# Order by single tiles, a lag of one block, and two steps moved to ScalarE in a fused two-layer graph kernel

## The chip, the cores and the metric

The kernel runs on the 8 cores of one Trainium2 chip. Each core computes 512 of the 4096 output rows and needs nothing from the others. The metric is the time on the device of the slowest core, in microseconds (us).

## What is computed

Two layers, each behind a layer norm and a relu, each added to its input: a gated graph layer (GRU), then attention over the graph. The adjacency matrix is dense in storage, 4096 x 4096 float32.

```python
def gnn(h, adj, W_msg, b_msg, W_ih, W_hh, b_ih, b_hh):
    agg = adj @ h
    msg = relu(agg @ W_msg.T + b_msg)
    return gru_cell(msg, h, W_ih, W_hh, b_ih, b_hh)

def attend(h, adj, beta):
    norm2 = norm(h, axis=1, keepdims=True)
    cos = beta * (h @ h.T) / (norm2 @ norm2.T + 1e-7)
    return softmax(cos + (1.0 - adj) * -1e9, axis=1) @ h

h = maximum(layernorm(x), 0);  x = x + gnn(h, adj, ...)
h = maximum(layernorm(x), 0);  x = x + attend(h, adj, beta)
```

Attention for 512 rows needs the keys and values of all 4096 nodes, so every core runs the first layer for all nodes, and the second for its own 512.

## The kernel before

**Aggregation.** The nodes are eight blocks of 512; block 0 is the core's own. For each block TensorE sums 32 tiles of 128 source nodes into one PSUM bank: `AGG[0]` and `AGG[1]` in turn. Two tiles are a piece (16 pieces a block, 128 in all), two pieces a load of 1 MB into a ring of four (`adj_ring`). A piece is multiplied whole in float32 (L872), or split: ScalarE writes a high f16 half (`split_hi`, L396), VectorE the rest (`split_lo`, L564), and TensorE runs three f16 matmuls a tile (L883 to L885). Block 0 is whole, in other blocks pieces 2, 3, 6, 7, 10, 11 and 14 are. A ring slot is free once TensorE has used a whole piece, or VectorE has split it; in block 0 VectorE also takes the maximum of the core's own adjacency (L583).

**Chain of a block.** After its sums are taken (`aggT`, L403) come: transposed node features, the message product, five products for the gates, r, hn and z on ScalarE, one more product (`in`), tanh, the gate on VectorE (`gT`), transposes of the GRU's output (L848), residual (L632), layer norm, relu (`z1`, L646, VectorE), squared norms (L437, ScalarE), an inverse square root by Newton steps (L520 to L527), the normalised rows (`h1n`, L666, VectorE), their transposes, and the keys as two f16 halves (`k_hi`, L445, and `k_lo`, L690). GRU and keys are transposed into the `AGG` bank that the block after next does not yet use. The values (`vals_hi`, `vals_lo`) lie over `xs`.

**Attention tiles.** For each of 32 tiles of 128 nodes: logits on TensorE (three matmuls, L943 to L945), the mask added on VectorE (L719), two exponentials on ScalarE (L457, L458), a low half and a sum on VectorE (L734, L728), and three matmuls that weigh the values (L975 to L977). A mask is four tiles of the core's own adjacency, loaded again: the first four groups into `mask_ring` (two buffers), the last four into the freed ring.

**Order.** Each engine runs one list in order, and waits on semaphores. The lists come from slots: slot s is TensorE's piece s; `STEP` says how many pieces after its block's last piece each step of a chain stands on its engine, `LAST_STEP` the same for block 7, and `tile_slots` gives each attention tile a slot, five pieces apart within the aggregation and two apart behind it. A slot does not wait for a time; it only sets the place in each engine's list. A matrix piece is split four pieces ahead of its use. Before, `gru turned` stands at 19 pieces and `keys turned` at 25, that is in the second block after, and tiles follow from piece 30.

Of the kernel before, what the change touches and what calls it, by code (L numbers as in the profile page):

```python
# [22 lines left out]
WHOLE = (2, 3, 6, 7, 10, 11, 14)  # L23
# [50 lines left out]
def build_program():
# [1002 lines left out]
```

## Time and profile before

| | |
|---|---|
| time, median of 3 runs | 389.85 us (387.82 to 390.57) |
| the profiled execution | 391.52 us |
| its span on the slowest core (core 1) | 389.9 us |
| spans of the eight cores | 377.1 to 389.9 us |
| TensorE busy | 322.8 us (83%) |
| VectorE busy | 280.9 us (72%) |
| ScalarE busy | 179.0 us (46%) |
| moved by DMA | 78.67 MB |

PE is TensorE, PEld its weight loads, DVE VectorE, ACT ScalarE, SP the engine that issues the loads. A float32 matmul is recorded as two instructions. Records of TensorE overlap, since matmuls are pipelined: its pace is read from starts. In brackets behind an instruction stands how long its engine sat idle before it, and which instruction released it. PEclk is the granted clock as a share of 2.4 GHz.

### The profile page before, as it was taken

Reading aid. Unit: us, or ns where it says so; the run is one execution under the profiler, and the core shown is the slowest. Engines: PE = TensorE matmul, PEld = TensorE weight load, DVE = VectorE, ACT = ScalarE, POOL = GpSimd, SP = SyncE. Lnnn points to the kernel's source line nnn. Section 1 sums busy time; section 2 is a strip of 40 time slices with the busy share of each in tenths; the row PEclk is TensorE's granted clock in tenths of the full one; section 3 lists DMA queues with packets and bytes.
Section 4 is the critical chain, followed back from the end, with each engine's and each line's share of the span. In section 5 each row is a group of like instructions: output and inputs, shape, how many; then the busy total and the mean of one; then the engine's idle time right before and its main releaser. Section 6 shows DMA issues by size and latency. Waiting matters only on the chain.

```text
span 389.9 us, 4897 instructions; the slowest of 8 cores (377.1 to 389.9 us)
## 1 busy us (share of the span) xinstructions
PE 322.8 (83%) x1091; PEld 144.1 (37%) x1091; DVE 280.9 (72%) x655; ACT 179.0 (46%) x326; POOL 1.2 (0%) x9
## 2 busy tenths in 40 slices
PE   0679849998959999989998999999999956832593
PEld 0233314443424444434444444444444422310241
DVE  3388895382469376987597787678967988698863
ACT  0237424252355158355635572477447235542552
POOL 1000000000000000000000000000000000000000
PEclk9969988999996999999999999999999996995677
DMA  6993993849980979476956647991957430000000
GB/s 151 288 345 124 298 338 121 292 159 335 311 304 0 354 248 366 161 276 200 336 181 254 235 198 250 340 335 60 329 236 286 176 148 0 2 1 1 1 2 30
DMA packets 11407, 78.67 MB, mean 202 GB/s; under 512 B 1520, under 2 KB 1520, under 8 KB 2032
## 3 DMA queue, kind: packets, MB, share of 16 engines
q1 hardware_dynamic: 11088, 78.32, 57.5%
q8 instruction: 11, 0.18, 0.2%
q14 instruction: 20, 0.16, 0.1%
q10 hardware_dynamic: 288, 0.00, 0.0%
HBM read 78.06 MB, written 0.26 MB: 201 GB/s over the span
## 4 chain that ended last, share of the span: by engine, by line
PE 32%; DVE 30%; issue 14%; DMA 13%; ACT 8%; DVEq 2%; SPq 0%; ACTq 0%
PE ps L872 10%; PE ps L889 7%; DMA adj_ring<-adj_t 6%; DVE split_lo L564 4%; DVE hT L583 4%; DMA mask_ring<-adj_t 4%; DMA xs<-x_nodes 3%; PE ps L883 3%; PE ps L884 3%; PE ps L885 3%; ACT split_hi L396 2%; DVE p L719 2%; DVE p_sum L728 2%; DVE p_lo L734 2%; DVE adj_ring L707 2%
## 5 line engine op out<-in xcount | busy, mean ns | idle before, releaser
L872 PE MATMUL ps<-adj_ring,h 128*128 128x512 f32 x260 | 126.7, 625 | 17.2 <-ACT h L385 16.0
L564 DVE SCALAR_TENSOR_TENSOR split_lo<-adj_ring,split_hi 128x1024 f16<-128x1024 f32 x63 | 76.3, 1221 | 44.4 <-ACT split_hi L396 39.6
L396 ACT ACTIVATE split_hi<-adj_ring 128x1024 f16<-128x1024 f32 x63 | 63.9, 1046 | 78.5 <-DMA adj_ring<-adj_t 78.5
L872 PEld LDWEIGHTS ps<-adj_ring,h 128*128 128x128 f32 x260 | 50.9, 201 | 72.6 <-issue 69.3
L883 PE MATMUL ps<-split_hi,h_hi 128*128 128x512 f16 x126 | 48.7, 387 | 8.8 <-DVE split_lo L564 5.2
L884 PE MATMUL ps<-split_lo,h_hi 128*128 128x512 f16 x126 | 48.7, 387 | 0.0
L885 PE MATMUL ps<-split_hi,h_lo 128*128 128x512 f16 x126 | 48.5, 385 | 0.0
L457 ACT ACTIVATE p_hi<-p,p_bias 128x512 f16<-128x512 f32 x32 | 23.0, 720 | 49.8 <-DVE p L719 48.2
L889 PE MATMUL ps<-msgT,wT 128*128 128x512 f32 x48 | 26.7, 639 | 4.6 <-ACT zT L428 4.6
L889 PE MATMUL ps<-hT,wT 128*128 128x512 f32 x48 | 25.5, 643 | 3.9 <-ACT msgT L418 3.9
L734 DVE TENSOR_TENSOR p_lo<-p,p_hi 128x512 f16<-128x512 f32 x32 | 22.0, 686 | 6.0 <-ACT p L458 5.1
L943 PE MATMUL ps<-q_hi,k_hi 128*128 128x512 f16 x32 | 13.3, 415 | 14.0 <-DVE p L719 9.5
L437 ACT ACTIVATE sq<-z 128x128 f32<-128x128 f32 x32 | 9.5, 297 | 29.0 <-DVE z L646 29.0
L458 ACT ACTIVATE p<-p,p_bias 128x512 f32<-128x512 f32 x32 | 22.6, 707 | 0.0
L883 PEld LDWEIGHTS ps<-split_hi,h_hi 128*128 128x128 f16 x126 | 12.5, 99 | 26.9 <-issue 15.2
L385 ACT ACTIVATE h<-xs,ln_shift,ln_scale 128x128 f32<-128x128 f32 x32 | 12.6, 480 | 16.4 <-DVE ln_shift L548 16.4
L728 DVE TENSOR_TENSOR p_sum<-p_sum,p 128x512 f32<-128x512 f32 x28 | 19.2, 684 | 0.7 <-DVE norm_inv L672 0.2
L884 PEld LDWEIGHTS ps<-split_lo,h_hi 128*128 128x128 f16 x126 | 12.5, 99 | 17.2 <-issue 5.5
L583 DVE TENSOR_TENSOR hT<-hT,adj_ring 128x1024 f32<-128x1024 f32 x14 | 17.2, 1225 | 1.7 <-DVE hT L583 0.5
L885 PEld LDWEIGHTS ps<-split_hi,h_lo 128*128 128x128 f16 x126 | 12.5, 99 | 15.5 <-issue 1.1
L889 PEld LDWEIGHTS ps<-hT,wT 128*128 128x128 f32 x48 | 9.8, 207 | 16.8 <-issue 16.8
L889 PEld LDWEIGHTS ps<-msgT,wT 128*128 128x128 f32 x48 | 9.3, 201 | 15.5 <-issue 14.9
(108 smaller groups left out, 362.2 us busy)
## 6 DMA issues: line engine op xcount, KB each, us to landing
adj_ring<-adj_t SPq DMA_DIRECT2D x68, 1024.0 KB, 8.0
mask_ring<-adj_t SPq DMA_DIRECT2D x4, 1024.0 KB, 11.5
xs<-x_nodes SPq DMA_DIRECT2D x1, 1280.0 KB, 17.8
xs<-x_nodes SPq DMA_DIRECT2D x1, 512.0 KB, 13.0
wT<-weights_t SPq DMA_DIRECT2D x1, 448.0 KB, 20.0
xs<-x_nodes SPq DMA_DIRECT2D x1, 256.0 KB, 3.0
out_nodes<-x_rest SPq DMA_DIRECT2D x1, 256.0 KB, 2.9
bias<-biases ACTq DMA_DIRECT2D x1, 3.5 KB, 3.3
```

Of the source, the lines that this page charges most:

```text
L396: nc.scalar.activation(split_hi[:, split_buffer(n), :, :], piece(n), ACT.Copy, scale=A_SCALE).then_inc(s_hi, 1)
L457: nc.scalar.activation(p_hi[:, t % PB, :], p32[:, t % PB, :], ACT.Exp, bias=p_bias[:, :], scale=1.0 / L_SCALE)
L458: nc.scalar.activation(p32[:, t % PB, :], p32[:, t % PB, :], ACT.Exp, bias=p_bias[:, :], scale=1.0 / L_SCALE).then_inc(s_p, 1)
L564: nc.vector.scalar_tensor_tensor(out=split_lo[:, split_buffer(n), :, :], in0=piece(n), scalar=A_SCALE, in1=split_hi[:, split_buffer(n), :, ...
L583: nc.vector.tensor_tensor(mx[:, :, :], before, piece(n), ALU.max).then_inc(s_mx, 1)
L728: nc.vector.tensor_tensor(p_sum[:, :], p_sum[:, :], p32[:, t % PB, :], ALU.add).then_inc(s_sum, 1)
L734: nc.vector.tensor_tensor(p_lo[:, t % PB, :], p32[:, t % PB, :], p_hi[:, t % PB, :], ALU.subtract).then_inc(s_pl, 1)
L872: last = nc.tensor.matmul(AGG[c % 2], lhsT=h0[:, j, :], rhs=piece(n)[:, q, :], start=j == 0, stop=j == NT - 1)
L883: nc.tensor.matmul(AGG[c % 2], lhsT=h0_hi[:, j, :], rhs=hi, start=j == 0, stop=False)
L884: nc.tensor.matmul(AGG[c % 2], lhsT=h0_hi[:, j, :], rhs=lo, start=False, stop=False)
L885: last = nc.tensor.matmul(AGG[c % 2], lhsT=h0_lo[:, j, :], rhs=hi, start=False, stop=j == NT - 1)
L889: return nc.tensor.matmul(dst, lhsT=wT[:, w, :], rhs=rhs, start=start, stop=stop, skip_group_check=True)
```

## The change

Five things are changed together.

- **Slots are single tiles.** A slot is now one tile (256 in the aggregation). All steps stand in the first 22 tiles behind their block; the first attention tile stands at 20, and one follows every 8 tiles, behind the aggregation every 2.
- **Own bank.** GRU and keys are transposed into `GC`, the bank of the r product, and no longer into `AGG`. TensorE's wait on `k_lo` moves from the start of a block's aggregation to the gate products.
- **Own loads kept.** The first two loads go to `mask_ring` and stay there as masks of groups 0 and 1. The other six masks are loaded into the same two buffers, each as soon as the group before last has had its mask added. The four late masks in the ring go.
- **Other pieces are whole.** `WHOLE_LOADS` names whole loads for each block: 64 pieces of blocks 1 to 7 in place of 49. Split loads are issued one place earlier where a whole one stands before them.
- **z1 and h1n on ScalarE.** VectorE only negates the means; ScalarE computes relu(x1 - mean) and the scaled rows.

```diff
-WHOLE = (2, 3, 6, 7, 10, 11, 14)
+WHOLE_LOADS = ((2, 5, 7), (0, 1, 2, 3, 4, 6), (1, 3, 4, 6), (1, 3, 4, 6), (0, 2, 3, 4, 6), (1, 2, 3, 4), (1, 3, 4, 6), (1, 2, 3, 4, 6))
...
-    "gru turned": 19, "residual": 21, "norms": 23, "invert": 23, "invert again": 23, "normalise": 23, "h1": 23,
-    "values high": 25, "values low": 24, "keys turned": 25, "keys high": 29, "keys low": 29, "norms kept": 31,
+    "gru turned": 9, "residual": 11, "norms": 14, "invert": 15, "invert again": 15, "normalise": 15,
+    "h1 normalised": 18, "values high": 22, "keys turned": 18, "keys high": 18, "keys low": 19, "values low": 22,
...
-SPACING, TAIL_SPACING = 5, 2
+ADD, EXP, SUM, LOW, WEIGH = 1, 2, 5, 3, 7
+SPACING, TAIL_SPACING = 8, 2
...
-    return n < NPC or n % NPC in WHOLE
+    return n < NPC or n % NPC // 2 in WHOLE_LOADS[n // NPC]
...
+def load_order():
+
+    return sorted(range(NLOAD), key=lambda i: (2 * i if whole(2 * i) else 2 * i - AHEAD, i))
...
     def piece(n):
 
-        load, half = n * H // Q, n % (Q // H)
-        return ring[:, load % RING, H * half:H * (half + 1), :]
+        load, half = n // 2, n % 2
+        home = ring[:, PLACE[load] % RING, :, :] if load >= MRING else mring[:, load, :, :]
+        return home[:, H * half:H * (half + 1), :]
...
+    MASK_SLOT = [SLOT[R * g] - 2 for g in range(NCH)]
+    MASK_LOAD = {SLOT[R * (g - MRING + 1) - 1] + ADD + 1: g for g in range(MRING, NCH)}
...
+            act.wait_ge(s_mean, o + 1)
+            if o:
+                act.wait_ge(s_vl, o)
+                act.wait_ge(s_h1n, o)
+            for r in range(R):
+                last = nc.scalar.activation(z1[:, r, :], x1[:, r, :], ACT.Relu, bias=mean_neg[:, r:r + 1])
+            last.then_inc(s_z1, 1)
...
+        def normalise(o):
+            act.wait_ge(s_hs, o + 1)
+            if o:
+                act.wait_ge(s_kps, o)
+            for r in range(R):
+                last = nc.scalar.activation(h1n[:, r, :], z1[:, r, :], ACT.Copy, scale=ln_y[:, R + r:R + r + 1])
+            last.then_inc(s_h1n, 1)
...
-            for r in range(R):
-                last = nc.vector.tensor_scalar(z1[:, r, :], x1[:, r, :], mv[:, r, 0:1], 0.0, ALU.subtract, ALU.max)
-            last.then_inc(s_z1, 1)
+                dve.wait_ge(s_z1, g)
+            nc.vector.tensor_scalar(mean_neg[:, :], mv[:, 0:R, 0], -1.0, None, ALU.mult).then_inc(s_mean, 1)
...
-            for r in range(R):
-                last = nc.vector.tensor_scalar(h1n[:, r, :], z1[:, r, :], ln_y[:, R + r:R + r + 1], None, ALU.mult)
-            last.then_inc(s_h1n, 1)
...
             if c >= 2:
                 pe.wait_ge(s_aggT, c - 1)
-            if c >= 3:
-                pe.wait_ge(s_kl, c - 2)
...
-            if s < NPIECE and whole(s):
-                aggregate_whole(s)
-            elif s < NPIECE:
+            if s < UNITS:
                 aggregate(s)
```

What this does to the order of instructions is seen on three engines.

TensorE in the aggregation, between the transposes of a block's GRU output and those of its keys (`gT`, `h1n`; L893 is a whole tile of the next block, two records each on the chip; L991 to L993 weigh an attention tile, L959 to L961 are logits). Before, the GRU of one block was transposed right behind the next block's sums, with the keys some forty rows later:

```order
L889 MATMUL ps<-aggT,wT 128x512
L872 MATMUL ps<-adj_ring,h 128x512 x2
L848 MATMUL ps<-ident,gT 128x128 x4
L883 MATMUL ps<-split_hi,h_hi 128x512
L884 MATMUL ps<-split_lo,h_hi 128x512
```

Now, in block 4's aggregation:

```order
L870 MATMUL ps<-ident,gT 128x128 x4
L893 MATMUL ps<-adj_ring,h 128x512 x2
L991 MATMUL ps<-p_hi,xs 128x512
L992 MATMUL ps<-p_lo,xs 128x512
L993 MATMUL ps<-p_hi,xs 128x512
L893 MATMUL ps<-adj_ring,h 128x512
L959 MATMUL ps<-q_hi,k_hi 128x512
L960 MATMUL ps<-q_lo,k_hi 128x512
L961 MATMUL ps<-q_hi,k_lo 128x512
L893 MATMUL ps<-adj_ring,h 128x512 x6
L870 MATMUL ps<-ident,h1n 128x128 x4
```

Nine tiles, one weighing and one logits stand between the two sets of transposes.

VectorE between the end of the inversion (`h_scale`) and the low half of the keys (`k_lo`); L594 and L564 are splits, L756 and L734 a tile's low half, L729 and L707 a mask. Before, with `k_lo` twelve rows further, behind the next block's first GRU steps and the mask:

```order
L662 TENSOR_SCALAR h_scale<-ln_y 128x4
L666 TENSOR_SCALAR h1n<-z,ln_y 128x128 x4
L734 TENSOR_TENSOR p_lo<-p,p_hi 128x512
L564 SCALAR_TENSOR_TENSOR split_lo<-adj_ring,split_hi 128x1024
L696 SCALAR_TENSOR_TENSOR xs<-z,h_scale,xs 128x128 x4
```

Now, in block 5's aggregation:

```order
L689 TENSOR_SCALAR h_scale<-ln_y 128x4
L756 TENSOR_TENSOR p_lo<-p,p_hi 128x512
L594 SCALAR_TENSOR_TENSOR split_lo<-adj_ring,split_hi 128x1024
L750 TENSOR_TENSOR p_sum<-p_sum,p 128x512
L594 SCALAR_TENSOR_TENSOR split_lo<-adj_ring,split_hi 128x1024
L729 SCALAR_TENSOR_TENSOR mask_ring<-mask_ring,one_less_own_max 128x2048
L712 SCALAR_TENSOR_TENSOR k_lo<-ps,k_scale,k_hi 128x512
```

The normalised rows have left VectorE, and the mask of the next group stands right ahead of `k_lo`.

ScalarE behind the last block's sums (`aggT`), where no pieces are left; a `p_hi` and a `p` row are the exponentials of one attention tile. Now:

```order
L414 ACTIVATE aggT<-ps 128x512
L423 ACTIVATE hT<-ps 128x512
L429 ACTIVATE msgT<-ps,bias 128x512
L436 ACTIVATE rT<-ps,b_half 128x512
L438 ACTIVATE qn<-ps,b_half 128x512
L439 ACTIVATE zT<-ps,b_half 128x512
L484 ACTIVATE p_hi<-p,p_bias 128x512
L485 ACTIVATE p<-p,p_bias 128x512
L443 ACTIVATE nT<-tT,bias 128x512
L484 ACTIVATE p_hi<-p,p_bias 128x512
L485 ACTIVATE p<-p,p_bias 128x512
L452 ACTIVATE z<-x_rest,mean_neg 128x128 x4
```

Before, sixteen pairs of exponentials stood behind that place, and block 6's keys too; now it is six pairs, and two of them stand ahead of the relu.

## Rows read from the trace of the kernel before

**Rows 1.** Busy time in stretches between a block's sums and the next; columns named first.

```profile
core 1: us, PE busy (x) PEld busy (x) DVE busy (x) ACT busy (x) POOL busy (x), PEclk, DMA share, GB/s
...
169.20:207.80 38.60, 37.00 (x135) 16.78 (x134) 30.63 (x65) 19.90 (x37) 0.00 (x0) 1.00 0.72 249
207.80:245.40 37.60, 37.60 (x141) 18.00 (x140) 27.95 (x65) 19.99 (x37) 0.00 (x0) 1.00 0.61 231
...
313.30:389.90 76.60, 42.96 (x175) 18.11 (x175) 57.16 (x143) 32.02 (x67) 0.00 (x0) 0.79 0.04 17
```

**Rows 2.** TensorE in time order (start, duration): ends of the loop, two waits in it.

```profile
56.88 0.59 PE L883 MATMUL ps<-split_hi,h_hi 128*128 128x512 f16 x1 [5.18 <-DVE split_lo L564]
...
116.80 2.05 PE L889 MATMUL ps<-msgT,wT 128*128 128x512 f32 x2 [4.19 <-ACT zT L428]
...
168.52 0.38 PE L883 MATMUL ps<-split_hi,h_hi 128*128 128x512 f16 x1 [1.85 <-DVE k_lo L690]
...
312.78 0.38 PE L885 MATMUL ps<-split_hi,h_lo 128*128 128x512 f16 x1
```

**Rows 3.** TensorE in time order in block 1: its pace at full clock.

```profile
66.47 0.60 PE L848 MATMUL ps<-ident,own_max_over_tiles 128*128 128x128 f32 x4
66.90 0.38 PE L883 MATMUL ps<-split_hi,h_hi 128*128 128x512 f16 x1
...
67.55 0.38 PE L883 MATMUL ps<-split_hi,h_hi 128*128 128x512 f16 x1
...
69.49 3.60 PE L872 MATMUL ps<-adj_ring,h 128*128 128x512 f32 x8
72.92 1.02 PE L889 MATMUL ps<-hT,wT 128*128 128x512 f32 x2
```

**Rows 4.** Who waited for whom: us in total, times, longest.

```profile
PE ps L883 <- DVE k_lo L690: 3.7, 3, 1.8
```

**Rows 5.** Groups by line: busy us, mean ns; idle before, releaser.

```profile
L564 DVE SCALAR_TENSOR_TENSOR split_lo<-adj_ring,split_hi 128x1024 f16<-128x1024 f32 x63 | 76.3, 1221 | 44.4 <-ACT split_hi L396 39.6 <-PE ps L885 3.6 <-DVE dT L612 0.7
L396 ACT ACTIVATE split_hi<-adj_ring 128x1024 f16<-128x1024 f32 x63 | 63.9, 1046 | 78.5 <-DMA adj_ring<-adj_t 78.5
...
L719 DVE SCALAR_TENSOR_TENSOR p<-mask_ring,ps 128x512 f32<-128x512 f32 x16 | 10.9, 682 | 1.4 <-DVE ln_va L648 0.7 <-DVE norm_inv L672 0.4 <-DVE dT L612 0.2
...
L707 DVE SCALAR_TENSOR_TENSOR mask_ring<-mask_ring,one_less_own_max 128x2048 f32<-128x2048 f32 x4 | 9.2, 2289 | 1.2 <-DMA mask_ring<-adj_t 1.2
```

**Rows 6.** VectorE in time order ahead of block 1.

```profile
42.65 7.87 DVE L583 TENSOR_TENSOR hT<-hT,adj_ring 128x1024 f32<-128x1024 f32 x6 [0.46 <-DVE hT L583]
50.44 4.56 DVE L571 SCALAR_TENSOR_TENSOR h_lo<-h,h_hi 128x512 f16<-128x512 f32 x3
```

**Rows 7.** VectorE in time order: steps of a chain in the tail.

```profile
325.67 0.88 DVE L646 TENSOR_SCALAR z<-x_rest,mv 128x128 f32<-128x128 f32 x4 [0.24 <-DVE mv L640]
...
328.88 0.16 DVE L653 TENSOR_SCALAR ln_va<-n 128x4 f32<-128x4 f32 x1
...
331.93 0.17 DVE L662 TENSOR_SCALAR h_scale<-ln_y 128x4 f32<-128x4 f32 x1
...
348.25 0.68 DVE L632 SCALAR_TENSOR_TENSOR x_rest<-ps,xs 128x512 f32<-128x512 f32 x1
...
350.01 0.38 DVE L640 BATCH_NORM_AGGREGATE mv<-stats 128x2 f32<-128x6 f32 x4
```

**Rows 8.** ScalarE in time order: node features at the start, squares, exponential, values.

```profile
31.76 7.80 ACT L385 ACTIVATE h<-xs,ln_shift,ln_scale 128x128 f32<-128x128 f32 x20 [7.21 <-DVE ln_shift L548]
...
326.64 0.31 ACT L437 ACTIVATE sq<-z 128x128 f32<-128x128 f32 x1 [1.82 <-DVE z L646]
...
327.91 0.72 ACT L457 ACTIVATE p_hi<-p,p_bias 128x512 f16<-128x512 f32 x1
...
333.88 1.27 ACT L450 ACTIVATE xs<-z,h_scale 128x128 f16<-128x128 f32 x4
```

**Rows 9.** VectorE in time order: the last keys and the last tile.

```profile
369.73 0.74 DVE L690 SCALAR_TENSOR_TENSOR k_lo<-ps,k_scale,k_hi 128x512 f16<-128x512 f32 x1
...
382.37 0.69 DVE L734 TENSOR_TENSOR p_lo<-p,p_hi 128x512 f16<-128x512 f32 x1 [1.05 <-ACT p L458]
```

More of the change, by code:

```diff
@@ L212, in build_program @@
     s_x1 = sem("x1_ready")
+    s_mean = sem("means_ready")
     s_z1 = sem("z1_ready")
@@ L338, in _ @@
         load_x(0)
-        for s in range(-Q // H * RING, LAST + 1):
-            i = s + Q // H * RING
-            if i % (Q // H) == 0 and i * H // Q < NLOAD:
-                load(i * H // Q)
-                if i * H // Q == 0:
-                    load_x(1)
-                if i * H // Q == 1:
-                    load_x(2)
-                if i * H // Q == RING - 1:
-                    sp.dma_start(wT[:, :, :], w_in).then_inc(s_w, 16)
-            for g in range(NCH):
-                if s == MASK_LOAD[g]:
-                    load_mask(g)
+        load(0)
+        load_x(1)
+        load(1)
+        load_x(2)
+        for place in range(2, MRING + RING):
+            load(place)
+        sp.dma_start(wT[:, :, :], w_in).then_inc(s_w, 16)
+        for s in range(LAST + 1):
+            place = s // Q + RING
+            if s % Q == Q - 1 and MRING + RING <= place < NLOAD:
+                load(place)
+            if s in MASK_LOAD:
+                load_mask(MASK_LOAD[s])
         sp.wait_ge(s_o, 1)
@@ L464, in _ @@
             h0_high(m)
-        for s in range(NPC - AHEAD, LAST + 1):
-            if s + AHEAD < NPIECE and not whole(s + AHEAD):
-                high(s + AHEAD)
+        for s in range(NT - 2 * AHEAD, LAST + 1):
+            n = s // 2 + AHEAD
+            if s % 2 == 0 and n < NPIECE and not whole(n):
+                high(n)
             if s in AT["sums taken"]:
@@ L745, in _ @@
         max_over_tiles()
-        for s in range(NPC - AHEAD, LAST + 1):
-            n = s + AHEAD
-            if n < NPIECE and not whole(n):
+        for s in range(NT - 2 * AHEAD, LAST + 1):
+            n = s // 2 + AHEAD
+            if s % 2 == 0 and n < NPIECE and not whole(n):
                 low(n)
-            if s == NPC:
+            if s == NT:
                 constants()
-            if s == NPC + 5:
+            if s == NT + 9:
                 max_of_rows()
-            if s == NPC + 10:
+            if s == NT + 17:
                 max_as_mask()
@@ L934, in keys @@
             for r in range(R):
-                last = turn(block_cols(AGG[(o + 1) % 2], r), h1n[:, r, :])
+                last = turn(block_cols(GC, r), h1n[:, r, :])
             last.then_inc(s_kps, 1)
```

138 lines of the change are left out of this document (67 added, 71 removed).

## The prediction

> **What bounds the kernel now.** I read the busy time by block first, then TensorE's instructions in order of time with its waits, then VectorE and ScalarE beside them. The profiled execution is core 1's: span 389.9 us, 391.52 us as timed, 1.7 above the median of 389.85. The busy table [rows 1] shows two halves: in the steady blocks of the aggregation TensorE is busy 85 to 100% of the time; in the last 76.6 us it is busy 43 us and VectorE 57.
>
> I call the stretch from TensorE's first piece of block 1 to its last of block 7 the loop, and what follows it the tail. The loop runs from 56.88 to 313.0 [rows 2]: 256.1 us. How much of that is work follows from TensorE's pace [rows 3]: starts lie 0.43 us apart for a set of four transposes (66.47 to 66.90), 0.645 for three f16 matmuls (66.90 to 67.55), 3.43 for eight float32 passes (69.49 to 72.92). A float32 matmul is two passes, so a tile of 128 source nodes costs 0.857 us whole and 0.644 split. The loop before holds 98 whole tiles (84.0), 126 split ones (81.1), seven times seven products (42.0), 19 sets of transposes for nodes, GRU and keys and two for the maximum (9.0), and 17 logits and 15 weighings of attention tiles (32 x 0.644 = 20.6): 236.7 us. So 19 us of the loop are lost: about 2.4 at half clock behind 56.88, some 7 where TensorE sat 4.19 us for zT and then ran at half pace (two passes in 2.05, against 1.02 at 72.92), and the rest in small waits such as the three on k_lo, 3.7 together [rows 2 to 4]. ScalarE waits 78.5 us for ring loads [rows 5]; little of that reaches TensorE.
>
> The tail is 76.9 us long because it holds 15 of the 32 attention tiles and two blocks' chains (GRU to keys), one behind the other on VectorE.
>
> **The change, part by part.**
>
> *More tiles in the loop.* A block's first tile now comes 20 tiles behind the block's end, and one follows every eight: 26 logits and 25 weighings lie in the loop, 51 x 0.644 = 32.8 us, 12.2 more. Of the loop's aggregation 128 tiles are whole (109.7) and 96 split (61.8): 171.5 against 165.1, 6.4 more. Products stay at 42.0; seven chains with three sets of transposes, and the maximum, cost 9.9, 0.9 more. TensorE's work in the loop becomes 256.2 us, 19.5 more, and nothing hides it: TensorE is what ends the loop. VectorE loses 15 splits of 1.22 [rows 5] and gains nine tiles of three passes.
>
> *Start of block 1.* Its first pieces are whole, so TensorE needs no split_lo there; it still waits for h_lo, whose instructions end at 55.0 (50.44 + 4.56) [rows 6]. The maxima ahead of it keep their pace (7.87 for six). Loop start 55.1, 1.8 earlier. The half clock behind the idle gap stays, 2.4.
>
> *Waits in the loop.* Before, GRU and keys were transposed a block later, when all was long done. Now the whole chain is laid beside 20 tiles. I walked one steady block. After the GRU transpose come residual, stats and their aggregation (348.25 to 350.39: 2.14), 0.24 wait and 0.16 for the mean; relu on ScalarE; squares (326.64 to 327.91: 1.27); inversion (328.88 to 332.10: 3.2); normalising on ScalarE; the keys' transposes [rows 7, 8]. A hand-over cost 0.09 from VectorE to ScalarE (326.55 to 326.64); I estimate 0.65 for all of them, TensorE's weight load among them. The two ScalarE steps are not in the trace of before. Below: 1.27, the four scaled copies of 333.88. Above: 1.6, four at the 0.39 of the 20 that have a scale and a bias (7.80). Normalising is like the lower; relu has a bias for each partition, and I take 1.4. Sum: 2.54 + 1.4 + 1.27 + 3.2 + 1.27 + 0.65 = 10.3. TensorE's own work between the two sets is nine tiles, a logits and a weighing: 7 x 0.857 + 2 x 0.644 + 1.29 = 8.6, or 9.0 with nine whole. So the keys come 1.3 to 1.7 late, and VectorE has two splits and a tile's addition between, which push the inversion by 0.3 to 0.6: 2.0 a block. Worked out likewise: the message product 0.5 late (the sums stand behind an exponential pair and often a split on ScalarE), the GRU transpose 0.4 (3.5 of candidate, tanh and gate against 3.1 of TensorE), the first logits 0.5, as k_lo stands behind the next mask, 2.29 on VectorE [rows 5]. Together 3.4 a chain; seven chains 23.8. Bounds: 2.0 if only what no queue can avoid is counted; 5.5 if the VectorE pieces between (1.22 for a split, 0.68 for an addition, 2.29 for a mask) fall on the path.
>
> *z1 and h1 on ScalarE.* VectorE did each set in 0.88 (325.67) [rows 7]; ScalarE adds 0.4 to 0.7 a set to the chain, which is in the sum above. The Trainium skill, "ScalarE: Activation LUTs", section "What ACT_TABLE_LOAD costs", gives about 280 ns + 0.833 ns an element for an ACTIVATE with a bias pointer, and an overlap of 93: by estimate 1.27 for the relu set too. By that the sum would be lower by 0.13 a chain, 0.9 in all.
>
> *Masks.* The first two loads stay as masks and six are loaded early, one a block; 2 MB fewer move. Split loads are issued a place earlier, so ScalarE should seldom wait for the ring, and the 4.19 us by way of zT go. I count the old losses as gone; if not, 5 to 9 us come back.
>
> *Tail.* One chain and six tiles are left. Counted from the loop's end: sums 1.1, msgT 2.9, ten gate passes behind a weighing and a logits 7.6, in product 10.1, tanh 11.8, GRU transposed 14.4 (passes of 0.68 [rows 5]; an exponential pair and two VectorE passes of tiles 26 and 27 lie between); 10.3 and half-clock transposes to the keys, 25.8; k_lo 27.5, the one mask in the shadow. Before, k_lo ended at 370.5 and the last p_lo at 383.06, 12.6 with more than six tiles' work between [rows 9]; for four I take 11: 38.5. From there 6.85 to the end of the span: 45.4. Bounds 42 (no tile work between chain steps) and 52 (half the steps held up by a tile's two passes).
>
> **Sum.** 55.1 + 256.2 + 2.4 + 23.8 + 45.4 = 382.9 against a span of 389.9: the loop costs 26.3 more, the tail 31.5 less, the start comes 1.8 earlier. Seven us off the median of 389.85 gives 383.
>
> **Rivals.**
>
> *The chain hides better*, about 1.8 a chain: 11 us less, 372. For it: VectorE had 9.6 us free in the block from 207.8 (37.6 against 27.95) [rows 1]. Against: 10.3 against 8.6 needs no queue.
>
> *The chain ends the block.* VectorE runs in order; mask, splits and tile passes stand ahead of inversion and k_lo. At 4.4 us a chain the gain is gone; at 5.5 the time is 398, slower. A gap may also grow to where the clock falls: after 4.19 us idle TensorE ran at half pace, after 1.85 us at 168.52 at full pace [rows 2]. The Trainium skill, "TensorE: Matmul & The Clock Gate", part 1, says that throttled is the default state and activity releases it; the trace agrees.
>
> *ScalarE is the wrong engine for z1 and h1.* Its queue holds splits (1.05) and exponential pairs (two of 0.72) [rows 5, 8]; if each set stands behind one, 2.4 a chain come on top, 17 in the loop: 400. For it: keys are the longest wait of the chain. Against: ScalarE is busy half of a block [rows 1], and the order puts both sets behind work that is done by then. The Trainium skill, same ScalarE page, "Rules for kernel authors", sends relu and multiplication to VectorE; by that rule this part loses.
>
> *The masks do not help*: ring waits persist as before, 9 us more, 392, no change.
>
> **How the numbers follow.** Forecast (376 to 390): 0.50. Hidden chain (under 376): 0.24. Chain bound (over 394): 0.14. ScalarE: 0.06. Ring waits: 0.06. With about a tenth left out on each side: 371 to 397. A measurement here tells about 1% from no change (386 to 394). Faster by more: 0.24 and 0.34 of the forecast, 0.58. Slower by more: 0.14 + 0.06 = 0.20. Within: 0.16 + 0.06 = 0.22.
>
> **What would show it.** The loop should end near 337 and the tail last 45, with block 7's k_lo 27 behind the loop's end. TensorE should wait about 2 us for h1n in each chain, under 0.6 for gT, hardly for ring loads, and run at full clock behind the start. ScalarE's wait for the ring should fall far below 78.5. I am wrong if the waits on a chain exceed 4.4 us, if the clock falls inside the loop, or if the tail takes over 52.

## The result and the profile after

The changed kernel takes 394.38 us (392.7 to 396.04), the one before 389.8 measured beside it: ratio 1.0131, 95% interval [1.0095, 1.0166], 1.3% slower. The profiled execution is core 7's, span 391.1 us, timed 392.7. The page of after, span and busy line:

```profile
span 391.1 us, 4763 instructions; the slowest of 8 cores (383.4 to 391.1 us)
...
PE 325.5 (83%) x1061; PEld 144.1 (37%) x1061; DVE 255.7 (65%) x584; ACT 187.3 (48%) x375; POOL 1.2 (0%) x9
```

Busy time of after by stretch (two steady blocks and the tail; columns as in [rows 1]):

```profile
178.00:219.25 41.25, 38.76 (x133) 17.38 (x132) 26.62 (x55) 20.56 (x42) 0.00 (x0) 1.00 0.68 222
219.25:263.58 44.33, 39.06 (x131) 17.11 (x130) 29.22 (x58) 24.45 (x47) 0.00 (x0) 0.96 0.75 239
344.60:391.10 46.50, 24.77 (x111) 10.59 (x109) 24.42 (x62) 19.18 (x44) 0.00 (x0) 0.76 0.02 7
```

A block of before took 37.6 to 38.6 us with TensorE busy nearly throughout [rows 1]; now it takes 41 to 44 and TensorE is idle 2.5 to 5.3 of them. The tail is 46.5 instead of 76.6. Loop end, chain waits and pace stand in TensorE's instructions of after, in order of time, as in [rows 2]:

```profile
53.36 1.19 PE L893 MATMUL ps<-adj_ring,h 128*128 128x512 f32 x1 [4.94 <-DVE h_lo L601]
...
82.51 0.63 PE L870 MATMUL ps<-ident,h1n 128*128 128x128 f32 x4 [2.07 <-ACT h1n L471]
82.97 1.02 PE L893 MATMUL ps<-adj_ring,h 128*128 128x512 f32 x2
...
246.53 0.63 PE L870 MATMUL ps<-ident,h1n 128*128 128x128 f32 x4 [2.00 <-ACT h1n L471]
...
251.54 0.38 PE L959 MATMUL ps<-q_hi,k_hi 128*128 128x512 f16 x1 [2.22 <-DVE k_lo L712]
...
252.40 0.38 PE L899 MATMUL ps<-split_lo,h_hi 128*128 128x512 f16 x1
252.61 0.49 PE L900 MATMUL ps<-split_hi,h_lo 128*128 128x512 f16 x1
252.89 0.63 PE L898 MATMUL ps<-split_hi,h_hi 128*128 128x512 f16 x1
...
290.21 1.02 PE L870 MATMUL ps<-ident,h1n 128*128 128x128 f32 x4 [2.23 <-ACT h1n L471]
...
344.40 0.38 PE L900 MATMUL ps<-split_hi,h_lo 128*128 128x512 f16 x1
```

The loop runs from 53.36 to 344.6, 291.2 us. By the pace of [rows 3] its work is 256.3, so 34.9 are lost. Who waited for whom (total, times, longest; the last wait for h1n, 4.9, and a gT of 3.7 lie in the tail):

```profile
PE ps L870 <- ACT h1n L471: 19.4, 8, 4.9
...
PE ps L870 <- DVE gT L652: 5.9, 5, 3.7
PE ps L959 <- DVE k_lo L712: 5.3, 3, 2.2
...
PE ps L905 <- ACT aggT L414: 3.7, 5, 1.2
```

Taken by the gaps between starts, the loop's part is h1n 15.6 in seven, k_lo 3.9, aggT 3.5, gT 2.9: 25.9. The rest is 2.5 at half pace behind 53.36, 3.5 at half pace twice inside the loop (252.6 to 256 and 290.2 to 293.8: starts of f16 matmuls 0.43 apart, then 0.21 again) and 3.0 in many small gaps. A wait of 2.07 at 82.51 is followed by full pace (two passes in 1.02).

ScalarE's loads come in time now: its wait for the ring is 9.2 us where it was 78.5 [rows 5].

```profile
L407 ACT ACTIVATE split_hi<-adj_ring 128x1024 f16<-128x1024 f32 x48 | 48.1, 1044 | 9.2 <-DMA adj_ring<-adj_t 9.2
```

One chain, first VectorE's list in the block of 192 to 207, then ScalarE's:

```profile
194.59 0.69 DVE L662 SCALAR_TENSOR_TENSOR x_rest<-ps,xs 128x512 f32<-128x512 f32 x1 [0.39 <-PE ps L870]
...
196.99 0.17 DVE L675 TENSOR_SCALAR ln_va<-mv 128x4 f32<-128x4 f32 x1
197.39 1.23 DVE L594 SCALAR_TENSOR_TENSOR split_lo<-adj_ring,split_hi 128x1024 f16<-128x1024 f32 x1 [0.24 <-DVE ln_va L675]
198.67 0.69 DVE L741 SCALAR_TENSOR_TENSOR p<-mask_ring,ps 128x512 f32<-128x512 f32 x1
199.27 1.22 DVE L594 SCALAR_TENSOR_TENSOR split_lo<-adj_ring,split_hi 128x1024 f16<-128x1024 f32 x1
200.41 0.16 DVE L680 TENSOR_SCALAR ln_va<-n 128x4 f32<-128x4 f32 x1
...
203.46 0.17 DVE L689 TENSOR_SCALAR h_scale<-ln_y 128x4 f32<-128x4 f32 x1
...
204.85 2.28 DVE L729 SCALAR_TENSOR_TENSOR mask_ring<-mask_ring,one_less_own_max 128x2048 f32<-128x2048 f32 x1
207.05 0.75 DVE L712 SCALAR_TENSOR_TENSOR k_lo<-ps,k_scale,k_hi 128x512 f16<-128x512 f32 x1
```

```profile
197.29 1.28 ACT L452 ACTIVATE z<-x_rest,mean_neg 128x128 f32<-128x128 f32 x4 [3.46 <-DVE mean_neg L674]
...
199.55 0.29 ACT L456 ACTIVATE sq<-z 128x128 f32<-128x128 f32 x1
...
203.78 1.28 ACT L471 ACTIVATE h1n<-z,ln_y 128x128 f32<-128x128 f32 x4 [2.62 <-DVE h_scale L689]
206.03 0.69 ACT L464 ACTIVATE k_hi<-ps,k_scale 128x512 f16<-128x512 f32 x1 [0.97 <-PE ps L870]
```

Two things stand one behind the other. The inversion starts at 200.41, 0.5 after the norms are there (199.93), because of two splits and an addition. And k_lo starts behind a mask of 2.28; in this block that costs only 0.3, as k_hi is not done before 206.72.

SyncE has a wait that the kernel before did not have (its queue's waits, total, times, longest):

```profile
SPq L342 <- DVE p L741: 28.9, 6, 6.8
```

At each of six mask loads it waits for VectorE's addition, and the ring's loads stand behind it.

### The profile page after: what moved, and what is told of

Its sections match the earlier page's. It is cut to its first block, busy times and chain, and to the rows that moved or that the text cites. A ratio compares the mean times of both kernels' runs of the same rounds, so it can differ in the third digit from the quotient of the medians.

```text
span 391.1 us, 4763 instructions; the slowest of 8 cores (383.4 to 391.1 us)
## 1 busy us (share of the span) xinstructions
PE 325.5 (83%) x1061; PEld 144.1 (37%) x1061; DVE 255.7 (65%) x584; ACT 187.3 (48%) x375; POOL 1.2 (0%) x9
## 4 chain that ended last, share of the span: by engine, by line
PE 52%; DVE 19%; DMA 10%; issue 9%; ACT 7%; DVEq 1%; SPq 1%; ACTq 0%
PE ps L893 17%; PE ps L905 13%; DMA adj_ring<-adj_t 5%; DMA xs<-x_nodes 4%; DVE hT L613 4%; PE ps L870 3%; PE ps L900 3%; PE ps L899 3%; PE ps L898 3%; ACT h1n L471 2%; DVE p L741 2%; PE ps L959 2%; DVE split_lo L594 2%; PE ps L961 1%; PE ps L960 1%
## 5 line engine op out<-in xcount | busy, mean ns | idle before, releaser
L893 PE MATMUL ps<-adj_ring,h 128*128 128x512 f32 x304 | 142.4, 603 | 7.1 <-DVE h_lo L601 4.9
L893 PEld LDWEIGHTS ps<-adj_ring,h 128*128 128x128 f32 x304 | 57.2, 193 | 65.5 <-issue 61.3
L594 DVE SCALAR_TENSOR_TENSOR split_lo<-adj_ring,split_hi 128x1024 f16<-128x1024 f32 x48 | 58.5, 1222 | 12.6 <-ACT split_hi L407 9.4
L407 ACT ACTIVATE split_hi<-adj_ring 128x1024 f16<-128x1024 f32 x48 | 48.1, 1044 | 9.2 <-DMA adj_ring<-adj_t 9.2
L484 ACT ACTIVATE p_hi<-p,p_bias 128x512 f16<-128x512 f32 x32 | 23.0, 719 | 45.4 <-DVE p L741 43.9
L898 PE MATMUL ps<-split_hi,h_hi 128*128 128x512 f16 x96 | 37.1, 387 | 0.0
L899 PE MATMUL ps<-split_lo,h_hi 128*128 128x512 f16 x96 | 37.0, 386 | 0.0
L900 PE MATMUL ps<-split_hi,h_lo 128*128 128x512 f16 x96 | 37.0, 385 | 0.0
L741 DVE SCALAR_TENSOR_TENSOR p<-mask_ring,ps 128x512 f32<-128x512 f32 x32 | 21.9, 686 | 15.8 <-PE ps L961 14.0
L756 DVE TENSOR_TENSOR p_lo<-p,p_hi 128x512 f16<-128x512 f32 x32 | 22.1, 690 | 13.1 <-ACT p L485 11.9
L893 PE MATMUL ps<-mask_ring,h 128*128 128x512 f32 x16 | 11.9, 913 | 13.3 <-ACT h L396 13.3
L870 PE MATMUL ps<-ident,h1n 128*128 128x128 f32 x32 | 5.9, 314 | 19.4 <-ACT h1n L471 19.4
L471 ACT ACTIVATE h1n<-z,ln_y 128x128 f32<-128x128 f32 x32 | 10.2, 390 | 20.0 <-DVE h_scale L689 20.0
L396 ACT ACTIVATE h<-xs,ln_shift,ln_scale 128x128 f32<-128x128 f32 x32 | 12.6, 480 | 14.3 <-DVE ln_shift L578 14.2
L729 DVE SCALAR_TENSOR_TENSOR mask_ring<-mask_ring,one_less_own_max 128x2048 f32<-128x2048 f32 x8 | 18.3, 2285 | 0.3 <-DVE one_less_own_max L628 0.3
L959 PE MATMUL ps<-q_hi,k_hi 128*128 128x512 f16 x32 | 13.0, 406 | 5.5 <-DVE k_lo L712 5.3
```

Source lines behind the costliest of these rows:

```text
L407: nc.scalar.activation(split_hi[:, split_buffer(n), :, :], piece(n), ACT.Copy, scale=A_SCALE).then_inc(s_hi, 1)
L484: nc.scalar.activation(p_hi[:, t % PB, :], p32[:, t % PB, :], ACT.Exp, bias=p_bias[:, :], scale=1.0 / L_SCALE)
L594: nc.vector.scalar_tensor_tensor(out=split_lo[:, split_buffer(n), :, :], in0=piece(n), scalar=A_SCALE, in1=split_hi[:, split_buffer(n), :, ...
L741: nc.vector.scalar_tensor_tensor(out=p32[:, t % PB, :], in0=masks(g)[:, t % Q, :], scalar=NEG * L_SCALE, in1=LOG[t % 2], op0=ALU.mult, op1 ...
L756: nc.vector.tensor_tensor(p_lo[:, t % PB, :], p32[:, t % PB, :], p_hi[:, t % PB, :], ALU.subtract).then_inc(s_pl, 1)
L893: last = nc.tensor.matmul(AGG[c % 2], lhsT=h0[:, j, :], rhs=piece(n)[:, u % H, :], start=j == 0, stop=j == NT - 1)
```

## The experiments

All ratios are to the kernel before, run beside it on the same chip; the changed kernel stands at 1.0131. Theory A: TensorE ends the loop, and its waits on the chain are lost time. B: the lists, VectorE's above all, set the block by their order. C: ScalarE is the wrong engine for z1 and h1. Others are named where they come up.

### Which engine

**z1 and h1n back on VectorE:**

```diff
-                last = nc.scalar.activation(z1[:, r, :], x1[:, r, :], ACT.Relu, bias=mean_neg[:, r:r + 1])
+                last = nc.vector.tensor_scalar(z1[:, r, :], x1[:, r, :], mv[:, r, 0:1], 0.0, ALU.subtract, ALU.max)
...
-                last = nc.scalar.activation(h1n[:, r, :], z1[:, r, :], ACT.Copy, scale=ln_y[:, R + r:R + r + 1])
+                last = nc.vector.tensor_scalar(h1n[:, r, :], z1[:, r, :], ln_y[:, R + r:R + r + 1], None, ALU.mult)
```

> The changed kernel with z1 and h1n back on VectorE, as in the kernel before; everything else as changed. Theory C (ScalarE is the wrong engine for the two steps): each set takes 0.88 us in place of about 1.3 to 1.6 and needs no hand-over, so h1n is ready 1.2 to 1.5 us earlier in every chain, the wait for it falls from 15.6 us to about 6, and the time by 8 to 10 us, to 384 to 386. Theory A says the same of the wait, and of the time as long as VectorE has room: it waits 47 us in front of the reset part, and gets 14 us more. Theory B: VectorE gets 14 us longer and the time does not fall, or rises by up to 10.

401.76 us, ratio 1.0342 [1.0267, 1.0417]. C falls: this part gains about 2% where it stands. TensorE's waits:

```profile
PE ps L869 <- DVE h1n L687: 18.6, 8, 4.0
...
PE ps L958 <- DVE k_lo L711: 12.0, 6, 3.6
```

The wait for h1n hardly changes; k_lo's rises from 5.3 to 12.0.

**The same part alone, in the kernel before** (z1 ahead of the squares in ScalarE's list, h1n at the old place of "h1"):

```diff
+            if s in AT["h1"]:
+                normalise(AT["h1"][s])
...
```

> The kernel before (389.8 us) with one part of the change alone: z1 and the normalised h1 on ScalarE (and the negated means that its bias needs). If ScalarE is the better engine for them wherever the tiles stand: 380 to 387 us, since the chain of norms no longer waits for VectorE's other work. If it only helps where orders stand in single tiles: within 2 us of 389.8. If it costs (eight instructions of 0.39 us a block on ScalarE against VectorE's, each chain longer): 391 to 398 us.

431.78 us, ratio 1.1108 [1.1067, 1.1148], outside every expectation. TensorE's and ScalarE's waits:

```profile
PE ps L901 <- ACT zT L430: 41.6, 7, 9.4
```

```profile
ACT h1n L462 <- DVE h_scale L679: 30.6, 8, 4.9
ACT z L443 <- DVE mean_neg L664: 24.5, 8, 6.7
```

In the old order norms, inversion and h1 stand in one place of the list, so ScalarE sits through VectorE's inversion, and everything behind it (zT among it) comes late. The same two steps gain 2% in the one order and lose 11% in the other. The Trainium skill, "ScalarE: Activation LUTs", "Rules for kernel authors", sends relu and multiplication to VectorE. The second run (1.1108) agrees in its outcome, the first (1.0342 with both on VectorE against 1.0131) does not; here the place in the list decided.

### VectorE's list and the keys' place

**Masks of blocks 1 to 7 earlier; more splits; keys later:**

```diff
-    MASK_SLOT = [SLOT[R * g] - 2 for g in range(NCH)]
+    MASK_SLOT = [SLOT[R * g] - (16 if g else 2) for g in range(NCH)]
```

> The changed kernel with one edit: the masks of groups 1 to 7 stand 14 tiles earlier on VectorE, where it waits for the gates (offset 4 of the block), in place of right ahead of k_lo. Theory A: the 2.29 us of the mask leave the path to k_lo; the waits for k_lo, 3.9 us, go, and the first addition of a tile comes earlier; the time falls by 2 to 4 us, to 390 to 392. Theory B: VectorE's idle 47 us ahead of the reset part take the mask and the end of each block comes earlier by more, 8 to 15 us, to 380 to 386.

392.6 us, ratio 1.0134 [1.0053, 1.0216]: no change. k_lo is gone from TensorE's longest waits, h1n's stay at 19.7. Another wait has come in (core 6):

```profile
PE ps L991 <- DVE p_lo L756: 6.4, 2, 3.7
```

Of these two waits for a tile's p_lo one, 2.8 us, lies in the tail, as in the changed kernel. The other, 3.7, lies in the loop, where core 7 of the changed kernel has none, and takes the place of k_lo's 3.9: B, in that the wait goes on to another step.

```diff
-WHOLE_LOADS = ((2, 5, 7), (0, 1, 2, 3, 4, 6), (1, 3, 4, 6), (1, 3, 4, 6), (0, 2, 3, 4, 6), (1, 2, 3, 4), (1, 3, 4, 6), (1, 2, 3, 4, 6))
+WHOLE_LOADS = ((2, 5, 7), (0, 1, 2, 3, 4, 6), (1, 3, 5), (1, 3, 5), (1, 3, 5), (1, 3, 5), (1, 3, 5), (1, 3, 5))
```

> The changed kernel with 16 more split pieces, 64 in place of 48 (63 before): whole loads are 1, 3 and 5 in blocks 2 to 7. TensorE's work falls by 32 tiles x 0.21 = 6.9 us, VectorE's rises by 16 x 1.22 = 19.5 us, ScalarE's by 17. Theory A: the loop gets shorter by about 7 us unless the two longer lists push the chain back; 387 to 392. Theory B: VectorE ends the block, so the time rises by 10 to 20 us, to 404 to 414.

416.69 us, ratio 1.0722 [1.0647, 1.0797], somewhat above what B said. VectorE is busy 66% of the span only, and still TensorE waits for it:

```profile
PE ps L870 <- ACT h1n L471: 22.1, 8, 5.3
PE ps L870 <- DVE gT L652: 16.8, 7, 3.7
...
PE ps L959 <- DVE k_lo L712: 11.7, 7, 2.2
```

```diff
-    "h1 normalised": 18, "values high": 22, "keys turned": 18, "keys high": 18, "keys low": 19, "values low": 22,
+    "h1 normalised": 18, "values high": 22, "keys turned": 21, "keys high": 21, "keys low": 22, "values low": 22,
...
```

> The changed kernel (394.4 us) with the three steps of a block's keys (turning the normalised h1, k_hi, k_lo) three tiles later in the next block, so that the chain of norms and inversion that they wait for has some 5 us more; the steps of ScalarE stand where they were. Theory A (the chain of waits was work that TensorE lacked cover for): the seven waits for the normalised h1, 15.6 us in the loop, fall below 4 us, and with them the falls of the granted clock that stand behind two of them, 3.5 us; the time is 376 to 384 us. Theory B (VectorE's list in its order ends a block, whatever TensorE waits for): the wait only moves to k_lo, aggT or gT, and the time stays within 4 us of 394. Theory D (the falls of the clock come by themselves, not behind the waits): the waits go, the falls stay, 380 to 386 us.

455.88 us, ratio 1.173 [1.1683, 1.1777]; none of the theories. (In the last block h1 and k_hi go from 11 to 12, so that an exponential stays ahead of them; with the keys' three steps moved and nothing else, the engines' lists wait for each other without end, so that kernel gave no time.) The attention tiles follow the keys by rule, so they moved too, against splits and gate steps:

```profile
PE ps L959 <- DVE k_lo L712: 29.6, 7, 4.8
PE ps L870 <- DVE gT L652: 23.6, 7, 3.7
```

With the masks early as well:

> As the kernel with the keys three tiles later, and the masks of blocks 1 to 7 made 15 tiles earlier, where VectorE waits for ScalarE anyway, instead of ahead of the inversion and of k_lo. A: as the former kernel less 0 to 3 us, since the last waits for k_lo (3.9 us in the loop) go too: 374 to 382. B: VectorE's list is relieved at its tightest place, so most of the gain comes with this edit and not with the other: 5 us or more below the former kernel.

452.96, ratio 1.1649 [1.1586, 1.1712]: neither A nor B, as the move itself costs 15%. With the masks early, four tiles more for the keys, one for msg, gates and products, and two for the GRU transpose:

> More cover for every step of a block that TensorE waits for: keys four tiles later, the message product and aggT one tile later, the gate products one later, gT two later, masks early. A: all waits inside the loop (25.9 us with k_lo, aggT and gT) go but for 5 us, the loop is 260 to 268 us instead of 291, and the time 366 to 376 us, below both kernels. B: the block is as long as VectorE's list, the loop stays above 280 us, 388 us or more.

427.87, ratio 1.1027 [1.0982, 1.1073], on B's side. Then the changed kernel with the keys eight later (26, 26, 27), which leaves the tiles at their places in a block:

> The changed kernel with the keys of a block and its first attention tile eight tiles later instead of three: tiles are eight apart, so the tiles stand at the same places of a block as in the changed kernel and only the keys' three steps move. What the three-later kernel (455.9 us) changed beside the keys, the places of the attention tiles among splits and gate steps, is unchanged here. Theory E (that phase cost the 60 us): 376 to 390 us, the waits for the normalised h1 below 3 us. Theory B (any moved step costs, since ScalarE and VectorE then hold k_hi and k_lo ahead of other work): above 400 us.

411.92, ratio 1.0585 [1.0524, 1.0646]. The waits for h1n inside the loop are gone, as wanted, and k_lo has them: 25.8 us in eight. Its VectorE rows (core 3) show why; k_hi was ready at 220.6:

```profile
220.38 0.68 DVE L750 TENSOR_TENSOR p_sum<-p_sum,p 128x512 f32<-128x512 f32 x1
220.98 1.22 DVE L594 SCALAR_TENSOR_TENSOR split_lo<-adj_ring,split_hi 128x1024 f16<-128x1024 f32 x1
222.12 2.28 DVE L729 SCALAR_TENSOR_TENSOR mask_ring<-mask_ring,one_less_own_max 128x2048 f32<-128x2048 f32 x1
224.32 0.74 DVE L712 SCALAR_TENSOR_TENSOR k_lo<-ps,k_scale,k_hi 128x512 f16<-128x512 f32 x1
```

So B holds for moves: a step that is given more time lands behind other work. Phase explains the difference between three and eight later at most, not the loss that stays.

### The chain's own length

**z1 and h1n one instruction each:**

```diff
+            nc.scalar.activation(z1[:, :, :], x1[:, :, :], ACT.Relu, bias=mean_neg[:, 0:1]).then_inc(s_z1, 1)
...
+            nc.scalar.activation(h1n[:, :, :], z1[:, :, :], ACT.Copy, scale=ln_y[:, R:R + 1]).then_inc(s_h1n, 1)
```

This kernel leaves out the means and scales of three of a block's four tiles: all four take the first one's. It serves to shorten the chain and is no version to use.

> The changed kernel (394.4 us) in which z1 and the normalised h1 of a block are each one instruction of 512 columns instead of four of 128 (all four tiles then take the first tile's mean and scale, so this part of the result is not the reference's): ScalarE's part of the chain is shorter by some 1.7 us a block (about 0.7 for 1.56, twice), no instruction changes its place. Theory A (TensorE waits for the chain's end and that is time lost): the seven waits for the normalised h1 (15.6 us) fall to 3 to 5 us, the falls of the clock behind them go, 378 to 384 us. Theory B (the three lists in their order set the block): the wait goes to k_lo or gT, 390 to 395 us. Theory D (the falls come by themselves): waits gone, falls stay, 383 to 387 us.

391.06 us, ratio 1.0061 [1.0033, 1.009]. Each is 0.72 instead of 1.28.

```profile
PE ps L866 <- ACT h1n L468: 14.2, 8, 4.1
PE ps L955 <- DVE k_lo L708: 8.5, 8, 2.8
```

h1n's waits lose 5.2 us in eight, 0.65 each of the 1.1 that the two steps are shorter, and k_lo's gain 3.2: B, in part. That the rest is hidden because the inversion waits for VectorE's splits anyway is argued from the chain above, not shown. With the masks early too:

> The changed kernel with both earlier edits: z1 and the normalised h1 each in one instruction of 512 columns (their part of the result then not the reference's), and the masks early. With the chain shorter alone (391.1 us) the waits for k_lo came to eight, 8.5 us; with the masks early alone (392.6) the waits for the normalised h1 stayed at 2 us. Theory F (each block has two limits in a row, h1n behind the inversion and k_lo behind VectorE's mask, and TensorE waits for the later): together more than the sum of both, 382 to 386 us, waits for k_lo under 3 us. Theory B (the lists' order decides and the wait goes on to the next step): 389 to 392 us.

389.56, ratio 1.003 [1.0002, 1.0059]: k_lo's waits fall to 3.1, the time by a third of a per cent more. Theory F, two limits in a row, is nearly right on the wait and said too much for the time: as with the masks early alone, waits for p_lo come in (6.6 in two, one of them 3.9 in the loop).

**z1 and h1n halved between the engines, masks early:**

```diff
-            for r in range(R):
+            for r in range(R // 2):
                 last = nc.scalar.activation(z1[:, r, :], x1[:, r, :], ACT.Relu, bias=mean_neg[:, r:r + 1])
...
+            for r in range(R // 2, R):
+                last = nc.vector.tensor_scalar(z1[:, r, :], x1[:, r, :], mv[:, r, 0:1], 0.0, ALU.subtract, ALU.max)
...
```

> The changed kernel with z1 and the normalised h1 halved between the engines: ScalarE makes tiles 0 and 1, VectorE tiles 2 and 3 beside it, and the masks early as in the former experiment (392.6 us). The chain is shorter by up to 1.5 us a block; VectorE has 1.2 us a block more. A: 7 x 1.5 = 10 us off 392.6, 380 to 384 us, below both kernels. B: VectorE's list decides, between that experiment and the one with both steps on VectorE (401.8 us): 393 to 399 us.

395.25, ratio 1.0156 [1.0105, 1.0207]: B (393 to 399), and not told apart from the masks early alone. The normalised h1 is halved in the same manner, and VectorE's half of z1 stands ahead of its inversion.

**Two Newton steps:**

```diff
         def invert_again():
-            newton(ln_y[:, 0:2 * R], ln_t[:, 0:2 * R], ln_h[:, 0:2 * R])
+            pass
```

> The changed kernel with two Newton steps instead of three in the inversion of a block (0.81 us less on VectorE, between the norms and the normalised h1; the inverse norms are then less exact). The inversion is the part that no list hides: F: the waits for the normalised h1 fall by 0.8 us each and k_lo, whose limit starts at the same inversion, comes 0.8 us earlier as well, so none of it is given back: 7 x 0.8 and 0.8 in the tail, with falls of the clock behind the waits 6 to 9 us, 385 to 389 us. B: within 2 us of 394.

388.1 us, ratio 0.9999 [0.9975, 1.0023]: 1.3% less than the changed kernel, some 5 us, of the 6.5 that 0.81 us in eight chains make. TensorE waits 14.2 for h1n instead of 19.4:

```profile
PE ps L870 <- ACT h1n L471: 14.2, 8, 4.5
```

No list hides this part of the chain, and shortening it shows for the most part. Control, the same edit in the kernel before:

> The kernel before (389 us) with two Newton steps instead of three in the inversion of a block, as in the two-step kernel made from the changed one (394.4 to 388.1). If the change made the chain the bound of each block, as theory F says, it is not the bound before: the tail alone is shorter by 0.8 us, 387 to 389 us. If the chain bounded the kernel before too: 382 to 385 us.

386.99, ratio 0.9971 [0.9942, 0.9999]: 0.3%, about what two chains in the tail make (1.6 us at most). So the length of the chain counts in every block only since the change.

**Inversion two tiles earlier in VectorE's list** (with masks early, two steps, h1n halved; without this edit that is the first kernel below):

```diff
-    "gru turned": 9, "residual": 11, "norms": 14, "invert": 15, "invert again": 15, "normalise": 15,
+    "gru turned": 9, "residual": 11, "norms": 14, "invert": 13, "invert again": 13, "normalise": 13,
```

> As the former kernel, and the inversion stands two tiles earlier in VectorE's list, ahead of the mask's addition of one tile and of one split, so that it starts when the norms are there (0.5 us a block earlier). F: 2 to 4 us below the former kernel. B: the addition and the split that now stand behind it come 2 to 3 us later and TensorE waits for p_lo or a split: equal to it or up to 8 us above.

414.16, ratio 1.0663 [1.0591, 1.0735], further up than B said. The tile's addition now stands behind the inversion, and in ScalarE's list that tile's exponentials, which wait for the addition, stand ahead of h1n:

```profile
ACT p_hi L484 <- DVE p L747: 71.4, 27, 6.0
```

(39.4 in the kernel without the edit.) SyncE's mask loads wait for the same additions: 54.9 us instead of 28.6.

### Loads, and a version that beats both

**Masks early, two Newton steps, only h1n halved:**

> The changed kernel with masks early, two Newton steps, and the normalised h1 halved (ScalarE tiles 0 and 1, VectorE 2 and 3 right behind the inversion; z1 stays on ScalarE). F: the chain is shorter by 0.8 + 0.6 us a block and k_lo waits for no mask: 7 x 1.4 = 10 us off 392.6, 380 to 384 us, below both kernels. B: 388 us or more.

388.8 us, ratio 1.0011 [0.9983, 1.004]: not what F summed, but what B said (388 or more). But the cores of one run lie far apart:

```profile
core 2: 372.0 us, clock 0.965
...
core 4: 386.9 us, clock 0.950
```

On core 4 ScalarE, in order of time, has a split that waits for its load. VectorE then waits 3.70 us for that split, so that a tile's addition comes at 135.15, the exponentials behind it, and aggT behind those; TensorE waits 3.15 us for aggT at 139.28:

```profile
131.03 2.00 ACT L407 ACTIVATE split_hi<-adj_ring 128x1024 f16<-128x1024 f32 x2 [4.38 <-DMA adj_ring<-adj_t]
136.26 0.72 ACT L484 ACTIVATE p_hi<-p,p_bias 128x512 f16<-128x512 f32 x1 [3.23 <-DVE p L747]
...
138.45 0.57 ACT L414 ACTIVATE aggT<-ps 128x512 f32<-128x512 f32 x1
```

The ring's next loads had been issued from 117.54 on, behind the mask load at 116.26, for which SyncE had waited. Hence theory G: SyncE's wait holds the loads. (It is 28.6 us on core 2 too, so it alone does not tell the cores apart.) **Mask loads six tiles later,** in the changed kernel:

```diff
-    MASK_LOAD = {SLOT[R * (g - MRING + 1) - 1] + ADD + 1: g for g in range(MRING, NCH)}
+    MASK_LOAD = {SLOT[R * (g - MRING + 1) - 1] + ADD + 7: g for g in range(MRING, NCH)}
```

> The changed kernel with one edit in SyncE's list: the load of a later mask stands six tiles (one or two loads) later, nothing else. SyncE issues in order and waits 28.9 us at the six mask loads for VectorE's addition (up to 6.8 us each, on every core), the ring's loads behind it. Theory G (that wait holds the ring's loads, which then land late and hold ScalarE, 1 to 12.5 us a core, and through it aggT): SyncE's wait there falls below 6 us, ScalarE's wait for loads below 4 us on the slow cores, the slow cores come near the fast one (383 of 391 us), 386 to 391 us. Theory A and F (only the chain counts): within 2 us of 394.

392.23, ratio 1.0108 [1.0047, 1.017]. SyncE's wait is gone, ScalarE's waits for loads fall to 0.3 to 3.6 us a core; the time is not told apart from 1.0131. The waits for h1n stay, 19.6 us. With the three reliefs:

> The kernel with three reliefs (masks early, two Newton steps, h1 halved; 388.8 us, its cores between 372 and 387 us, those at 385 to 387 with 15.9 to 21.5 us of ScalarE's waits for loads, those at 372 to 377 with 5.6 to 7.6) and the mask loads six tiles later. G: the slow cores lose their late loads and fall to 373 to 379 us, so that the time is 376 to 381 us, below both kernels. If the lateness of loads is not SyncE's order but the memory that the cores share: within 2 us of 388.8.

383.15, ratio 0.9884 [0.9845, 0.9923]: 1.3% below the same kernel without it, less than G said (cores 371.4 to 373.0 with 0.5 to 1.9 us of ScalarE's waits for loads, 379.4 to 381.2 with 6.3 to 8.0). So the loads counted once the chain did not cover them. Four cores of each run are late, at 384.9 to 386.9 us without the edit and at 379.4 to 381.2 with it; the other four moved less, 372.0 to 376.9 without it and 371.4 to 373.0 with it.

**And the sums ahead of the split in ScalarE's list:**

```diff
+            if s in AT["sums taken"]:
+                sums(AT["sums taken"][s])
             if s % 2 == 0 and n < NPIECE and not whole(n):
                 high(n)
-            if s in AT["sums taken"]:
-                sums(AT["sums taken"][s])
```

> The kernel with four reliefs (383.2 us) in which ScalarE's list takes a block's sums out of the bank (aggT) ahead of the split's high half of that tile instead of behind it (1.04 us). TensorE's first step of a block waits for aggT, 0.7 to 3.2 us in four or five of the blocks. F: the chain starts some 0.8 us earlier in six blocks, 378 to 381 us. B (the split then comes later and VectorE and TensorE wait for it): 383 us or more.

381.25 us, ratio 0.9828 [0.9804, 0.9853], the fastest of all, 1.7% below the kernel before and 0.6% below the former (the intervals touch). TensorE's waits (core 7):

```profile
PE ps L876 <- ACT h1n L471: 10.6, 8, 4.2
...
PE ps L965 <- DVE k_lo L718: 3.5, 2, 1.9
```

aggT is no longer among its longest. Two Newton steps are part of it, worth 0.3% to the kernel before.

## Why the prediction was wrong

383 us was forecast, 394.4 came; the range (371 to 397) holds it, the sign is wrong. Made against spans the sum was 382.9 and 391.1 came: 8.2 more. The other 3.2 are medians: before's profiled run lay 1.7 above its median, after's 1.7 below.

- *Work in the loop*: 256.2 said, 256.3 measured. *Start*: 55.1 said, 53.36, which is luck: it hides 1.7 of the loop's miss of 8.8 (282.4 said, 291.2 measured).
- *The chain*: the parts of the walked block were right. Inversion 3.2 as said, normalising 1.28 against 1.27, squares 1.27 and the list's delay 0.5 within 0.3 to 0.6. For relu I took 1.4 and it takes 1.28; the estimate of 1.27 from the Trainium skill, "ScalarE: Activation LUTs", "What ACT_TABLE_LOAD costs", was the better one. A chain's waits are 3.7, not 3.4: 2.1 us more in seven. By step, in seven chains: h1n 15.6 (14.0 said), aggT 3.5 (3.5), gT 2.9 (2.8), k_lo 3.9 (3.5). That the last agrees is luck: 0.5 in each chain was said, and two waits came, the longer 2.2.
- *The half clock*, the larger of two terms that failed by being put at nothing: I counted it once, behind the start (2.4; 2.5 measured), and not in the loop. It fell there twice on core 7, 3.5 us, behind waits of 2.00 and 2.22 and of 2.23. I had named such a fall as what would make the forecast wrong, with 4.19 and 1.85 us as the nearest rows, and given it no share of the sum.
- *Small gaps*, the other one: none counted, 3.0 measured.
- *Tail*: 45.4 said, 46.5 measured; k_lo ends 28.7 behind the loop's end, 27.5 was said.

-1.7 + 0.1 + 2.1 + 0.1 + 3.5 + 3.0 + 1.1 = 8.2. That is core 7's account, and the other cores of the same run show that the half clock is not the whole of it. The clock fell in the loop of every core, one to four times, but the number does not go with the time: cores 1, 2 and 4 had one fall and took 390.1 to 390.4 us, core 3 had two and took 383.4. On those three ScalarE waited 11.2 to 12.5 us for ring loads and TensorE 4.4 to 4.9 for aggT; on core 3 it was 1.0 and 2.3. By these rows a core is late by falls of the clock or by loads that still come late; the sum for the loop has no term for either.

Put on the chains, the loop of core 7 loses (34.9 - 2.5) / 7 = 4.6 a chain; 4.4 was the point at which I said the gain is gone. So the price of the rival *the chain ends the block* was reached, but not by its condition: the waits alone, 3.7, stay under 4.4. That each chain's length now counts is shown by the two Newton steps (1.3% here, 0.3% in the kernel before). Where the expected gain went: the tail gave back 30.4 as forecast (31.5), the loop grew by 35.1 where 26.3 were forecast.

*ScalarE is the wrong engine* fell, but only in this order. *Masks*: the ring waits fell as said, 78.5 to 9.2 on core 7, though to 12.5 on core 2; that the mask loads put a new wait into SyncE's list I did not see, though the diff moves them there. It cost nothing that could be measured in the changed kernel, and 1.3% in the relieved one.

What stays open: the fall of the clock was not tried by itself, so that it costs 3.5 us is read from core 7's rows alone; why half of the relieved kernel's cores still wait for loads and take 6 to 10 us more; whether two Newton steps and the later mask loads alone would do; and what each of the five parts of the change is worth, as only z1 and h1n, and in part the whole pieces, were taken back by themselves.

## What to carry to other kernels

When a chain is laid beside a loop, add up its length against the work beside it, and then look at what stands ahead of each of its steps in every engine's list, SyncE's too: here moving keys or inversion cost 4 to 16% against the same kernel without the move, and shortening the inversion gave 1%. To relieve such a chain, shorten the part that no list hides (the inversion) or take away what stands ahead of a step (mask loads 1.3%, a split 0.6%), rather than move the step: each of the five kernels that moved keys or inversion lost 4% or more. And where a loop has a wait of 2 us in each block, give falls of the clock a term in the sum, and look at all cores: here it was one to four falls in seven blocks, on core 7 two for 3.5 us.

## What was not expected of the hardware

The granted clock fell from 2.4 to 1.2 GHz inside the loop, once in a block in which TensorE was busy 88%, behind waits of only 2.0 to 2.2 us; at 251.54 the next six matmuls still ran at full pace and the half pace came 1.1 us later, for some 3 us. The length of a wait does not tell by itself: on the same core waits of 2.07, 2.10, 2.10 and 2.17 us for h1n were followed by full pace, as a wait of 1.85 was in the kernel before [rows 2], while on core 0 the half pace came at once behind a wait of 2.07. The Trainium skill, "TensorE: Matmul & The Clock Gate", part 1, has the throttled state as the default that activity releases; these rows agree, as the full pace came back after some 3 us of work.

Eight cores that run one program on equal loads differed by up to 15 us in a run (372.0 to 386.9), those over 384 us with 15.9 to 21.5 us of ScalarE waiting for loads and those under 377 with 5.6 to 7.6; the time is that of the slowest.
